# Eight fused passes of 256 tokens with resident expert weights, in place of three stages over 2,048 tokens

**Trace summary.** One profiled execution on the slowest core, in us unless ns is written; L12 is line 12 of the kernel. 1 busy time (PEld: TensorE's weight loads), 2 busy tenths in 40 slices (PEclk: granted clock), 3 DMA queues, 4 the chain that ended last, 5 costly groups with the idle time before them and its releaser, 6 DMA issues.

```text
span 1438.3 us, 13185 instructions; the slowest of 8 cores (1423.0 to 1438.3 us)
## 1 busy us (share of the span) xinstructions
PE 985.6 (69%) x3766; PEld 394.1 (27%) x3837; DVE 460.4 (32%) x954; ACT 195.2 (14%) x402; POOL 179.3 (12%) x221
## 2 busy tenths in 40 slices
PE   2753475695695694263677678758769809998985
PEld 0332231121121121121223223322324304443432
DVE  4221243472472475115221221132220003433432
ACT  1300043323423321000000100010010000000000
POOL 6520004404404422000000000000000000000000
PEclk9755568888887887587778798778879959999998
DMA  8100049558455259982000200020023184777786
GB/s 194 66 0 6 2 174 302 198 154 285 147 169 153 88 154 182 212 242 117 1 1 0 117 1 0 0 117 0 0 43 75 47 216 161 278 263 249 245 297 231
DMA packets 25518, 186.57 MB, mean 130 GB/s; under 512 B 7592, under 2 KB 8361, under 8 KB 12522
## 3 DMA queue, kind: packets, MB, share of 16 engines
q1 hardware_dynamic: 9274, 84.52, 16.6%
q0 software_dynamic: 12720, 34.11, 13.4%
q10 hardware_dynamic: 3456, 67.11, 12.6%
HBM read 119.15 MB, written 83.89 MB: 141 GB/s over the span
## 4 chain that ended last, share of the span: by engine, by line
PE 41%; DMA 23%; DVE 12%; issue 9%; POOL 4%; another core or an unknown queue 4%; ACT 4%; DVEq 1%; SPq 1%; ACTq 0%; POOLq 0%
PE psA L787 16%; DMA XF<-xsp_f 11%; PE psA L822 5%; DMA xsp_b<-U 4%; PE psA L544 3%; POOL sqs L954 3%; DMA Bt_hi<-bt_in 3%; DMA xsp_f<-U 3%; PE ps L727 2%; PE ps L632 2%; DVE sqs L440 2%; PE psX L716 2%; PE psA L692 2%; DVE cvt L420 1%
## 5 line engine op out<-in xcount | busy, mean ns | idle before, releaser
L787 PE MATMUL psA<-X,At_sb 128*128 128x512 bf16 x1001 | 254.2, 414 | 2.1 <-issue 1.3
L822 PE MATMUL psA<-htl_b,Bt_hi 128*128 128x512 bf16 x502 | 134.1, 387 | 39.1 <-DMA Bt_hi<-bt_in 38.6
L531 DVE SCALAR_TENSOR_TENSOR XF<-psA,XF 128x512 f32<-128x512 f32 x128 | 88.3, 692 | 191.8 <-PE psA L822 109.4
L787 PEld LDWEIGHTS psA<-X,At_sb 128*128 128x128 bf16 x1024 | 106.8, 106 | 142.8 <-issue 45.8
L822 PE MATMUL psA<-htl_a,Bt_lo 128*128 128x512 bf16 x501 | 134.2, 388 | 13.1 <-DVE XF L531 12.4
L954 POOL TENSOR_TENSOR sqs<-ubf 128x512 bf16<-128x512 bf16 x128 | 131.3, 1056 | 67.5 <-PE ps L632 54.0
L629 PE MATMUL ps<-ubf,sumw 128*128 128x512 bf16 x125 | 64.8, 518 | 61.8 <-ACT ubf L836 60.0
L836 ACT CAST ubf<-U 128x512 bf16<-128x512 f32 x128 | 74.3, 617 | 172.0 <-PE ps L629 78.5
L692 PE MATMUL psA<-ln1w,cm_T 128*128 128x512 bf16 x309 | 95.6, 406 | 0.7 <-issue 0.5
L423 DVE TENSOR_TENSOR U<-U,cvt 128x512 f32<-128x512 f32 x128 | 89.9, 702 | 14.1 <-DVE cvt L420 0.9
L420 DVE TENSOR_TENSOR cvt<-psA,Rb 128x512 f32<-128x512 f32 x128 | 87.7, 685 | 11.3 <-PE psA L695 10.9
(11 more groups left out here) (167 smaller groups left out, 698.3 us busy)
## 6 DMA issues: line engine op xcount, KB each, us to landing
U<-u_in SPq DMA_DIRECT2D x16, 2048.0 KB, 8.4
xsp_f<-U ACTq DMA_DIRECT2D x16, 2048.0 KB, 11.7
XF<-xsp_f SPq DMA_DIRECT2D x32, 1024.0 KB, 5.5
y_out<-XF ACTq DMA_DIRECT2D x8, 4096.0 KB, 16.9
xsp_b<-U POOLq DMA_DIRECT2D x16, 1024.0 KB, 12.9
X<-xsp_b SPq DMA_DIRECT2D x3, 4096.0 KB, 12.2
At_sb<-at_in POOLq DMA_DIRECT2D x32, 256.0 KB, 36.1
X<-xsp_b SPq DMA_DIRECT2D x2, 2048.0 KB, 13.8
```

The lines of the kernel that those rows point to most:

```text
L531: v.scalar_tensor_tensor(xf[:, dd * 512:(dd + 1) * 512], psA.ap()[:, pb * 512:(pb + 1) * 512], 2.0, xf[:, dd * 512:(dd + 1) * 512], ALU.mu ...
L787: t.matmul(psA.ap()[:, pb * 512:(pb + 1) * 512], At_sb.ap()[:, db * 1024 + kr * 128:db * 1024 + (kr + 1) * 128], blk_ap(xb, db), start=(db ...
L822: m = t.matmul(psA.ap()[:, pb * 512:(pb + 1) * 512], bt.ap()[:, (kb % 4) * DM + d * 128:(kb % 4) * DM + (d + 1) * 128], htl_ap(kb, s1 * 51 ...
```

**Starting point.**

| what | before |
|---|---|
| time, median of 3 runs | 1446.9 us (1444.13 to 1449.98) |
| the profiled execution, slowest core's span | 1438.3 us |
| spans of the 8 cores | 1423.0 to 1438.3 us |
| PE busy | 985.6 us (69%) |
| VectorE busy | 460.4 us (32%) |
| ScalarE busy | 195.2 us (14%) |
| GpSimd busy | 179.3 us (12%) |
| bytes moved by DMA, mean rate | 186.57 MB, 130 GB/s |
| granted TensorE clock, mean of the slowest core | 0.803 |
| chain that ended last | PE 41%, DMA 23%, DVE 12%, issue 9% |

**Reference program.**

```python
x = x + conv(K, LN(x)) + D*LN(x)              # K: 4096 taps, from a 64-state complex SSM
z = LN(x)
scores = z @ Wr.T                             # [N,4096] x [4096,64]
gates = softmax(top16(scores)); G = scatter(gates)
h = einsum('nd,krd->nkr', z, A)               # 1,024 rank features
out = einsum('nkr,kdr->nd', h * G[:, :, None], B) * 2.0
x = x + out
```

**Change tried.** The whole program is rewritten around eight passes of 256 tokens. A and B are loaded once and stay in SBUF in bfloat16. Convolution chunks are 256 features (a pair of 128-blocks). x1 stays on chip in a ring of 24 slots of 512 float32, with a bfloat16 copy for the A products, and is neither stored nor read back. A products are token-major: 128 tokens are the stationary operand, and the 1,089 columns of scores, row sum and h are the moving one, in three parts. Sums of squares come from ScalarE squares accumulated on GpSimd. The first layernorm's statistics of passes 1 to 7 come from a second, token-major copy of u by `bn_stats`, spread to rows through HBM. The convolution of pass g+1 is interleaved with the B products of pass g. The setup is rebuilt (packed inputs, doublings S/T 1 to 16, no round trip through HBM) and runs beside the loads.

```diff
-u_in = [NS1, 128, NBLK * F1]; xsp_f, xsp_b, kp_dram Internal
+u_in = nc.dram_tensor("u_in", [NG, 128, 8192], F32, kind="ExternalInput")
+ut_in = nc.dram_tensor("ut_in", [NTOK, DM], F32, kind="ExternalInput")
+at_in = nc.dram_tensor("at_in", [128, 32 * AW], F32, kind="ExternalInput")   # AW = 1090
+A_sb = alloc("A_sb", [128, 32 * AW], BF16)
+B_sb = alloc("B_sb", [128, 8 * 4096], BF16)
+ring = alloc("ring", [128, NR * 512], F32)                                   # NR = 24
+x1b = alloc("x1b", [128, 32 * GT], BF16)                                     # GT = 256
...
+    def tensor_chunk(t, g, i):
+        t.wait_ge(v_xn, C + 1)
...
+        t.matmul(Y[:, 0:256], cm_T.ap()[:, 0:128], x0, start=True, stop=first)
...
+            t.matmul(S, cm_E.ap()[:, 0:128], x0, start=True, stop=False)
+            m = t.matmul(S, cm_E.ap()[:, 128:256], x1, start=False, stop=first)
+                m = t.matmul(S, cm_M.ap(), cur, start=False, stop=True)
...
+            t.matmul(Y[:, 0:256], cm_O.ap()[:, 0:128], cur, start=False, stop=True)
+        t.matmul(Y[:, 256:512], cm_T.ap()[:, 128:256], x0, start=True, stop=False)
+        m = t.matmul(Y[:, 256:512], cm_T.ap()[:, 0:128], x1, start=False, stop=first)
+            m = t.matmul(Y[:, 256:512], cm_O.ap()[:, 128:256], cur, start=False, stop=True)
...
+    def tensor_a(t, g, tb, pi):                    # PART_W = [353, 368, 368]
+        if q >= 2:
+            t.wait_ge(v_ap, q - 1)
+        for db in range(32):
...
+            m = t.matmul(psA[q % 2].ap()[:, 0:PART_W[pi]], tok_block(db, tb), a_cols(db, pi),
+                         start=(db == 0), stop=(db == 31))
...
+    def tensor_b(t, g, i):
+        if Q >= 2:
+            t.wait_ge(v_o, Q - 1)
+        if i == 0:
+            t.wait_ge(a_ht, 2 * g + 2)
+        if g == 0 and i % 2 == 0:
+            t.wait_ge(bl[i // 2], 16)
+        for j in range(2):
+            for kb in range(8):
+                m = t.matmul(bank[:, j * 256:(j + 1) * 256], B_sb.ap()[:, c:c + 128],
+                             hgT.ap()[:, kb * 256:(kb + 1) * 256], start=(kb == 0), stop=(kb == 7))
...
+    def prog_tensor(t):
+        tensor_setup(t)
+        for i in range(NP):
+            tensor_chunk(t, 0, i)
+        for g in range(NG):
+            ...                                    # A, token block 0: three parts, sums of squares
+            tensor_a(t, g, 1, 0)
+            tensor_turn(t, g, 0)
+            tensor_a(t, g, 1, 1)
+            tensor_a(t, g, 1, 2)
+            if nx:
+                tensor_chunk(t, g + 1, 0)
+                tensor_chunk(t, g + 1, 1)
+            tensor_turn(t, g, 1)
+            if nx:
+                tensor_chunk(t, g + 1, 2)
+            for i in range(NP):
+                tensor_b(t, g, i)
+                if nx and i + 3 < NP:
+                    tensor_chunk(t, g + 1, i + 3)
...
+    def pool_sub(p, g, i):                         # waits for the ring load and for MR
+        p.tensor_sub(halves(tmp...), halves(slot(P)), M_B).then_inc(p_sub, 1)
+    def pool_acc(p, g, i):
+            p.tensor_add(acc.ap(), acc.ap(), sq.ap()).then_inc(p_acc, 1)
+    def prog_gpsimd(p):
+        p.wait_ge(u0l[7], 16)
+        for k in range(16):
+            p.dma_start(out=A_sb.ap()[:, k * 2 * AW:(k + 1) * 2 * AW], in_=at_in...).then_inc(al[k], 16)
+        for i in range(NP):
+            pool_sub(p, 0, i)
+        p.wait_ge(sv, VN["consts"])
+        for k in range(8):
+            p.dma_start(out=B_sb.ap()[:, k * 4096:(k + 1) * 4096], in_=bt_in.ap()[k]).then_inc(bl[k], 16)
...
+    def prog_sync(y):
...
+                for k in range(16):
+                    sync_tok(y, g + 1, k)          # three buffers, each waits for an earlier bn_stats
+                sync_spread(y, g + 1)              # mean and rstd out to HBM and back
...
+            for i in range(NP):
+                Q = 16 * g + i
+                y.wait_ge(v_o, Q + 1)
+                y.dma_start(out=bass.AP(y_out, ...), in_=slot(Q)).then_inc(stl[Q % NR], 16)
+                if Q >= 1 and Q - 1 + NR < 16 * NG:
+                    sync_load(y, Q - 1 + NR)       # waits for the slot's store
```

More of the change, by code:

```diff
@@ L131, in build_nc @@
[L131 to L141, removed]
@@ new lines, in build_nc, with ws @@
+    woff = [B_OFF]
+    def ws(name, cols, dtype=F32, rows=128):
+        sz = cols * (4 if dtype == F32 else 2)
+        h = nc.alloc_sbuf_tensor_at(name, [rows, cols], dtype, offset=woff[0])
+        woff[0] += ((sz + 63) // 64) * 64
+        assert woff[0] <= B_OFF + 65536
+        return h
+    pk = ws("pk", PKW)
+    Sc = [ws(f"Sc{k}", 128) for k in range(17)]
+    Tc = [ws(f"Tc{k}", 128) for k in range(17)]
+    Vr = ws("Vr", 256)
+    Wk = ws("Wk", 257)
+    onesf = ws("onesf", 128)
+    dgS = ws("dgS", 128)
@@ new lines, in build_nc @@
+    dgT = ws("dgT", 128)
+    GA = ws("GA", 128, rows=2)
+    GU = ws("GU", 128, rows=2)
+    vv = ws("vv", 12)
+    Fv = ws("Fv", 6)
+    Ft = ws("Ft", 6)
+    rd = ws("rd", 2)
+    Uv = ws("Uv", 2)
+    ut = ws("ut", 2)
+    smc = ws("smc", 24)
+    xk0 = ws("xk0", 64)
+    xk1 = ws("xk1", 64)
+    xkt = ws("xkt", 64)
+    T0f = ws("T0f", 128)
+    lnu = ws("lnu", 4 * 512, BF16)
+    lnq = ws("lnq", 4 * 512, BF16)
+    mtmp = ws("mtmp", 256)
+    etmp = ws("etmp", 256)
+    msq = ws("msq", 256)
@@ new lines, in build_nc @@
+    u0l = [sem(f"u0_load{k}") for k in range(8)]
+    ldr = [sem(f"ring_load{k}") for k in range(NR)]
+    stl = [sem(f"ring_store{k}") for k in range(NR)]
+    tkl = [sem(f"tok_load{k}") for k in range(3)]
+    al = [sem(f"a_load{k}") for k in range(16)]
+    bl = [sem(f"b_load{k}") for k in range(8)]
+    mrs, mrl = sem("mr_store"), sem("mr_load")
+    sv, sa, st_, sg = sem("setup_v"), sem("setup_a"), sem("setup_t"), sem("setup_g")
+    a_ln, t_ln, q_ln = sem("a_ln"), sem("t_ln"), sem("ln_chain")
@@ new lines, in slot, with xpair, pc, sm @@
+    def slot(P):
+        return ring.ap()[:, (P % NR) * 512:(P % NR) * 512 + 512]
+    def xpair(i):
+        return x1b.ap()[:, i * 512:(i + 1) * 512]
+    def pc(c, n=1):
+        return pk.ap()[:, PK_C + c:PK_C + c + n]
+    def sm(i, n=1):
+        return smc.ap()[:, i:i + n]
+    def gs(i, n=1):
+        return gsm.ap()[:, i:i + n]
+    IDF = pk.ap()[:, PK_I:PK_I + 128]
+    JM = pk.ap()[:, PK_J:PK_J + 128]
+    BM = pk.ap()[:, PK_BM:PK_BM + 128]
+    M_B = bass.AP(MR, 0, [[512, 128], [0, 2], [1, 256]])
@@ new lines, in build_nc, with halves @@
+    R_B = bass.AP(MR, 256, [[512, 128], [0, 2], [1, 256]])
+    def halves(ap2d):
+        return ap2d.rearrange("p (a b) -> p a b", a=2)
+    (K_EX, K_C4, K_HS, K_LI2, K_ARR, K_LIC, K_DEN, K_RDEN, K_D0R, K_D0I, K_NC4, K_DAR, K_SI, K_T, K_DD2,
+     K_RDD, K_G0, K_G1, K_E1, K_E2, K_BVH, K_NE2) = range(22)
+    TS = (["bv", "dot", "ga", "gu", "oS", "oT", "bh"]
+          + [f"{a}{k}" for k in range(1, 9) for a in ("S", "T", "V", "W")]
+          + ["e0", "e1"]
+          + [n for k in range(9, 17) for n in ([f"S{k}", f"T{k}"] + (["Wx"] if k == 9 else [])
+                                               + ([f"R{k}"] if k >= 13 else []))]
+          + ["R17", "kb", "t1", "od"])
@@ new lines, in vector_setup @@
+        v.wait_ge(pkl, 16)
+        done(v.tensor_mul(sm(K_LI2), pc(C_LI), pc(C_LI)))
+        done(v.tensor_copy(sm(K_LIC), pc(C_LI)))
+        v.wait_ge(sa, 1)
+        own()
+        done(v.scalar_tensor_tensor(sm(K_ARR), sm(K_EX), 2.0, pc(C_LR), ALU.mult, ALU.subtract))
+        own()
+        done(v.scalar_tensor_tensor(sm(K_DEN), sm(K_ARR), sm(K_ARR), sm(K_LI2), ALU.mult, ALU.add))
+        own()
+        done(v.reciprocal(sm(K_RDEN), sm(K_DEN)))
+        own()
+        done(v.tensor_scalar(sm(K_D0R, 2), sm(K_ARR, 2), sm(K_RDEN), None, ALU.mult))
@@ new lines, in vector_setup @@
+        done(v.tensor_copy(Wk.ap()[:, 0:1], pc(C_CS)), "W0")
+        for k in range(1, 17):
+            v.wait_ge(st_, TN[f"S{k}"])
+            done(v.tensor_copy(Sc[k].ap(), psA[0].ap()[:, 0:128]), f"S{k}")
+            if k not in AT:
+                v.wait_ge(st_, TN[f"T{k}"])
+                done(v.tensor_copy(Tc[k].ap(), psA[1].ap()[:, 0:128]), f"T{k}")
+            if k <= 8:
+                w = 1 << (k - 1)
+                v.wait_ge(st_, TN[f"V{k}"])
+                done(v.tensor_copy(Vr.ap()[:, 256 - 2 * w:256 - w], psY[0].ap()[:, 0:w]), f"V{k}")
+                v.wait_ge(st_, TN[f"W{k}"])
+                done(v.tensor_copy(Wk.ap()[:, w:2 * w], psY[1].ap()[:, 0:w]), f"W{k}")
+            if k == 8:
+                own()
+                done(v.tensor_copy(cm_M.ap(), Tc[8].ap()))
+            if k == 9:
+                v.wait_ge(st_, TN["e1"])
+                done(v.tensor_copy(cm_E.ap(), psY[0].ap()[:, 0:256]), "E")
+                v.wait_ge(st_, TN["Wx"])
+                done(v.tensor_copy(Wk.ap()[:, 256:257], psY[1].ap()[:, 0:1]), "Wx")
+                done(v.tensor_copy(idb.ap(), IDF))
+            if k == 12:
+                vector_ln0(v)
+            if k >= 13:
+                v.wait_ge(st_, TN[f"R{k}"])
```

(301 more changed lines are left out.)

1371 lines of the change are left out of this document (419 added, 952 removed).

**Estimate beforehand.** The prediction took loads to bound pass 0 and TensorE the later passes: 220 us for pass 0, 581 for passes 1 to 7 and 9 for the last stores gave 810 us, range 735 to 915.

**Effect.** Change in run time: -29.3%.

The changed kernel takes 1020.79 us (median of 4 runs, 1019.55 to 1030.17) against 1445.54 us before: a ratio of 0.707, 95% interval 0.704 to 0.710. The profiled execution has a span of 1018.1 us. The kernel is faster by 29%, but 211 us slower than predicted. Some executions run in a slower state, in which the cores of one die show a lower granted clock than the others, and times are compared here without them.

The account below looks back on a forecast made before the run.

Parts of the forecast that it names:

- I add 9 us a pass for the turn from A to B and for waits.: Each pass between A and B products: gates, transposes, sums of squares and waits on evacuations add 9 us to 74.
- The pass at the clock of stage 3, 83 us.: Passes 1 to 7: TensorE bounds each, 74 us at clock 0.95 plus 9 for turn and waits, 581 us in all.
- the count of columns: TensorE in each pass: 69,700 columns of A products, 65,500 of B, about 32,000 of convolution, 167,000 in all, 70 us.
- where 41 had been counted: Interleaved half of each pass, B products with the next convolution: TensorE takes 41 us, above VectorE's 33 and GpSimd's 34.
- GpSimd is the closer one: in float32 it may be slower.: Interleaved half of a pass: GpSimd's 32 operations at 1.06 us take 34 us, under TensorE's 41, but may be slower.
- Pass 0 is bound by loads, 220 us.: First pass: loads run 210 us from about 10 us on, with setup, convolution and A products hidden beneath.
- The term of 210 us: Loads of pass 0: 34.7 MB of weights and about 10 MB of u at 213 GB/s take 210 us.
- The way to end slower: 256 KB ring loads take 36.1 us, not 5.5: 190 us a pass, about 1,560 us; slower overall had chance 0.03.

**Why the prediction was right in its direction and wrong in its size.**

The main cause first. The kernel is 425 us faster because the rewrite gets to its first convolution product 140 us earlier, never stops for a reload of A, B or x1 between stages, and multiplies fewer columns; no run separates these shares. Without the new statistics of passes 1 to 7 it would be 697 us faster than before (748.8 us). So 272 us are given back by one new chain, the layernorm statistics of the next pass, and that is the excess over the prediction. Sixteen token-major loads in three small buffers, `bn_stats`, a store of 512 single values to HBM and a broadcast load (these two are called the spread) follow one another, can only start when the B products of the pass before are done, and outlast the A products that should cover them. The chain is paid for at two places in each pass: the A products wait for evacuations that stand behind `bn_stats` in VectorE's program, and the turn to the B products waits for the spread. With that chain left out, the kernel took 748.8 us in place of 1020.8.

- **Where the gain came from.** In the traces, the first convolution product starts at 54.1 us after and 194.1 before, behind the rebuilt setup and smaller first loads: 140 us. The 82 us between the last convolution product of stage 1 (608.2) and the first A product (690.7), with column sums, the reload of x1 and the first gates, are gone as a stretch of their own. The rest, about 198 of the 420 us between the profiled spans, is fewer columns and less waiting: over the whole kernel PE is busy for 744 us in place of 986 and idle for 274 in place of 453.
- **"I add 9 us a pass for the turn from A to B and for waits."** This is the step that failed. The turn was counted as gates, transposes and evacuations; the statistics chain of the next pass was in the diff and in no term. In one pass it runs from 365.6 to 422.4 us, 57 us, against 31 us that the A products need by themselves. Its price is 36.3 us a pass (117.1 with it, 80.8 without): the A products take 47.9 us in place of 30.5, the turn 20.6 in place of 3.5, and the B products with the convolution 48.5 in place of 46.8. Six such passes are 218 us, and pass 0 paid 49 more: its gated h was complete at 196.4 us in place of 147.6. Left out of the sum was thus the whole side chain; the 9 us for the rest of the turn were not too small, as a pass without the chain is within the 83 us.
- **The price is waiting, and the lower clock hides in it.** On the slowest core PE was busy for 93.3 us of a pass at a granted clock of 0.74, and without the chain for 74.7 at 1.00, so half of the 36.3 us looks like slower products. It isn't: over passes 1 to 6 the clock was 0.79 on two cores and 0.85 to 0.87 on the other six, PE was busy for 88.6 to 88.7 us of a pass on the two and for 82.0 to 83.1 on the six, and yet a pass took 117.6 to 117.7 us on the two and 116.7 to 117.2 on the six. And with the spread left out the A products took 47.7 us at a clock of 0.89, as at 0.75 with it. The chain sets these stretches, and slower products fill time that would be waited away. What shows of the clock's own cost is the 1 us a pass between the cores, and the 1.7 us of the B products. Just behind the wait of 14.18 us the convolution's 256-column products came every 0.21 us, which is the 1.2 GHz level; without the chain they come every 0.11 us, the 2.4 GHz level. That the clock recovers when the chain is taken out is shown by the runs; by which property of the waits it falls is not.
- **"The pass at the clock of stage 3, 83 us."** Without the chain a pass took 80.8 us, so the count of columns was sound. It held partly by luck: the clock was 1.00 rather than 0.95, and the interleaved half took 46.8 us where 41 had been counted.
- **"GpSimd is the closer one: in float32 it may be slower."** It was: 1.27 us an operation where 1.06 was taken from a bfloat16 product, plus a wait of 0.69 us for VectorE in each pair. Pairs come every 3.19 us, where TensorE needs 2.56. VectorE's multiply, taken at 0.69 us, stretched to 1.17 beside GpSimd and lies on the ring of multiply, convolution and add that gives this beat. The ring costs some 8 us a pass (an estimate); without the statistics it is the next limit. It was read from one timeline and not taken apart by a run.
- **"Pass 0 is bound by loads, 220 us."** The B products of pass 0 began at 197.9 us and ended at 244, but the loads of the weights were not the reason. A's last part landed by 81 us and B's by 143. The term of 210 us set bytes and rate in different units: 34.7 MB is the weights in float32, while the 213 GB/s count what is written, and A is written as bfloat16 (32 issues of 256 KB, 8.4 MB for its 16.8 MB). The page counts 17.32 MB for all weights; those and 10 MB of u at 213 GB/s would be 128 us, an estimate. The wait was again for pass 1's statistics, whose loads ran beside B's and took, with `bn_stats`, from 79.9 to 156 us, and for the store and the broadcast load behind them. With the chain left out, B began at 149.0.
- **The way to end slower** (ring loads of 36.1 us each) did not come: the 256 KB ring loads landed in 3.4 us.
- **The other explanation of the excess time**, that TensorE's own rate under load sets the pass, so that removed waits come back as slower products, fell. With only the spread left out the time was 884.2 us and the clock 0.91 to 0.92; with the whole chain out, 748.8 us and 0.97 to 0.98.
- **Which part of the chain.** Store and broadcast load alone, placed under the A products, left the pass at 81.4 us and the time at 772.3; the loads and `bn_stats` alone, without the spread, at 98.0 and 884.2. So the loads and `bn_stats` cost 17 us a pass in the A products (2 of them because the last 64 products, behind the wait, took 12.1 us in place of 10.1), and the spread behind them 19 more, almost all in the turn. Storing the same 512 values as 128 runs of 16 bytes instead of single values of 4 took the time to 890.6 us: 130 of the 137 us that the spread costs are the price of its layout. What it would bring to put VectorE's evacuations ahead of `bn_stats`, or to give the token loads space of their own so that they could start before B ends, was not tried.

**What to carry to other kernels.**

In a fused loop, write down for each stage what the next iteration needs before it can start, and add the length of that side chain from its earliest start, which is set by the buffers it shares; compare it with the work meant to cover it before adding up the engines' busy times. Price a transfer by its number of separate runs, not by its bytes: 2 KB in single values held up a pass longer than 256 KB in rows. Look at what stands behind a waiting instruction in the same engine's program: here `bn_stats` waited for a load, and the evacuations behind it held up TensorE. Before a longer busy time is called a cost of its own, compare cores that ran at different clocks: if the stretch is as long on both, something else sets it.

**What the runs showed of the hardware that was not expected.**

- A store of 512 single float32 values to HBM and the 256 KB broadcast load behind it took 24 to 29 us together, whichever way they were split: 8.65 and 16.29 us in one pass, 20.83 and 5.09 in another. With 128 runs of 16 bytes the load was issued 1.6 to 2.8 us after the store and took 3.9 us in the median. Why the load slowed as well is open.
- VectorE's multiply of two float32 operands in SBUF took 0.68 us with GpSimd idle and 1.05 us in the mean, up to 1.79. With the statistics left out it took 1.17 us in the interleaved half, beside GpSimd's operations. `scalar_tensor_tensor` with one operand in PSUM stayed at 0.69 us beside the same operations. The Trainium skill, in "SBUF — State Buffer", section "SBUF: two separate sides", says that a VectorE operation with two SBUF inputs and a GpSimd operation that reads SBUF exclude each other at a shared port; the trace agrees in that only the multiply stretched, and one that began at 339.78 us inside a GpSimd operation (339.13 to 340.40) ended at 340.95, 0.55 us after it.
- Products of 256 columns hid their weight loads as well as those of 512: 16 of them took 1.75 us at full clock, 0.109 us each.
- In one execution two neighbouring cores were granted a clock of 0.79 over passes 1 to 6 and the other six 0.85 to 0.87, with the same program. Their passes were at most 1.1 us longer, of 117.
